# An fp32 path for the first two expert units of each layer in a four-layer network, with the router between them

### Which function is being tuned?

```python
logits = xf @ gate_w + gate_b                      # xf: normed tokens, 1024 x 64
top_w, top_i = jax.lax.top_k(logits, 2)            # the softmax stands before or behind it
for e in range(8):
    h = jax.nn.gelu(xf @ W1[e] + b1[e], approximate=False)
    out = out + w_dense[:, e:e + 1] * (h @ W2[e] + b2[e])
```

### What does the change do?

Units 0 and 1 of each expert part take the normed tile and the loaded W1 in fp32, one product per half with 64 contracted rows (`up_straight`); the later units go as before (`up_split`). The router's product goes between unit 0 and unit 1, and the `busy` products in front of unit 0 go. The first unit is handed to Gelu whole, in layers 1 to 3 the tanh for the routing follows it. In layer 0 the second tanh moves from unit 1 to unit 2, and the tanhs come behind the eviction of a unit's result. The search for the first maximum compares the shifted values with zero and multiplies by the rank in one instruction instead of two. In layers 1 to 3 `split(k, l)` and `route(l)` become `route(k, l)`.

```diff
@@ -271,6 +271,8 @@
 
         TRANSPOSE_AT = 3
 
+        STRAIGHT = 2
+
         SUM_ON_POOL = 5
 
         NORM_TAIL = [5, 4, 4, 4, 4, 4, 4, 4, 4]
@@ -322,17 +324,48 @@
             def experts(l, k):
 
                 fc, base = fc_of[l], unit_base[l]
-                if l:
-                    pe.wait_ge(S["ln_out"], 2 * k + 2)
+                units = NE * fc
+
+                def router():
+                    if l == 0:
+                        pe.wait_ge(S["ones_set"], 1)
+                        pe.wait_ge(S["routed"], 2)
+                        mm(bank[7][:, 0:INNER * 16], ones[:, :], routed[:, :], start=True, stop=True)\
+                            .then_inc(S["route_logits0"], 1)
+                        return
                     pe.wait_ge(S[f"l{l}_loaded"], 16)
                     for i in range(TILES):
                         last = mm(bank[7][:, i * 16:(i + 1) * 16], tile(normed[k], i), P(f"l{l}", "router"),
                                   start=True, stop=True)
                     last.then_inc(S["route_logits"], 1)
-                busy(1 if l else 8, bank[0][:, :])
-                pe.wait_ge(S[f"w1_split{l}"], 2)
-                pe.wait_ge(S[f"w2_loaded{l}"], 16)
-                units = NE * fc
+
+                def up_straight(u):
+
+                    e, f = divmod(u, fc)
+                    at = e * HIDDEN[l] + f * 128
+                    if u == 0:
+                        pe.wait_ge(S["ln_out"], 2 * k + 2)
+                    for h in range(HALVES):
+                        r = slice(64 * h, 64 * h + 64)
+                        last = mm(both[u % 2][:, h * 512:(h + 1) * 512], stage[l][r, at:at + 128], normed[k][r, :],
+                                  start=True, stop=True)
+                    last.then_inc(S["moe_hidden"], 1)
+
+                def up_split(u):
+
+                    e, f = divmod(u, fc)
+                    at = e * HIDDEN[l] + f * 128
+                    pe.wait_ge(S["moe_gelu"], base + u - 1)
+                    if u == STRAIGHT:
+                        pe.wait_ge(S[f"w1_split{l}"], 2)
+                        pe.wait_ge(S["split_lo"], 4 * l + 4)
+                        pe.wait_ge(S["split_hi0"], 2 * l + 2)
+                        pe.wait_ge(S["split_hi1"], 2 * l + 2)
+                    for h in range(HALVES):
+                        out = both[u % 2][:, h * 512:(h + 1) * 512]
+                        mm(out, w1_hi[l][:, at:at + 128], split_x[h][:, :], start=True, stop=False)
+                        last = mm(out, w1_lo[l][:, at:at + 128], split_x[h][:, :], start=False, stop=True)
+                    last.then_inc(S["moe_hidden"], 1)
 
                 def wide_at(e):
 
@@ -371,21 +404,13 @@
                             last.then_inc(S["moe_y_first"], 1)
                     last.then_inc(S["moe_y"], 1)
 
+                pe.wait_ge(S[f"w1_loaded{l}"], 16)
                 for u in range(units):
-                    e, f = divmod(u, fc)
-                    if u >= 2:
-                        pe.wait_ge(S["moe_gelu"], base + u - 1)
-                    at = e * HIDDEN[l] + f * 128
-                    for h in range(HALVES):
-                        out = both[u % 2][:, h * 512:(h + 1) * 512]
-                        if u == 0:
-                            pe.wait_ge(S["split_lo"], 4 * l + 2 * h + 2)
-                            pe.wait_ge(S[f"split_hi{h}"], 2 * l + 2)
-                        mm(out, w1_hi[l][:, at:at + 128], split_x[h][:, :], start=True, stop=False)
-                        last = mm(out, w1_lo[l][:, at:at + 128], split_x[h][:, :], start=False, stop=True)
-                        if l and h == 0 and u == 0:
-                            last.then_inc(S["moe_half"], 1)
-                    last.then_inc(S["moe_hidden"], 1)
+                    (up_straight if u < STRAIGHT else up_split)(u)
+                    if u == 0:
+                        router()
+                    if u == 1:
+                        pe.wait_ge(S[f"w2_loaded{l}"], 16)
                     wides(u, False)
                     if u:
                         down(u - 1)
@@ -430,9 +455,6 @@
                 last.then_inc(S["l0_mixed"], 1)
 
             norm(1, x[1], x_ready(1))
-            pe.wait_ge(S["ones_set"], 1)
-            pe.wait_ge(S["routed"], 2)
-            mm(bank[7][:, 0:INNER * 16], ones[:, :], routed[:, :], start=True, stop=True).then_inc(S["route_logits0"], 1)
             experts(0, 1)
             norm(2, total, lambda j: pe.wait_ge(S["l0_term"], 2 * (NE - 1) + j + 1))
 
@@ -723,23 +745,18 @@
                     if u >= 3:
                         sc.wait_ge(S["moe_y"], base + u - 2)
 
-                    by_halves = l and u == 0
-                    for cut in (slice(0, 512), slice(512, 1024)) if by_halves else (slice(0, 1024),):
-                        if by_halves and cut.start == 0:
-                            sc.wait_ge(S["moe_half"], l)
-                        else:
-                            sc.wait_ge(S["moe_hidden"], base + u + 1)
-                        last = act(hidden[u % 3][:, cut], both[u % 2][:, cut], ACT.Gelu,
-                                   bias=P(f"l{l}", "e_b1")[:, e * fc + f:e * fc + f + 1])
-                        if by_halves and cut.start == 0:
-                            between(-1)
-                    last.then_inc(S["moe_gelu"], 1)
-                    between(u)
+                    sc.wait_ge(S["moe_hidden"], base + u + 1)
+                    act(hidden[u % 3][:, :], both[u % 2][:, :], ACT.Gelu,
+                        bias=P(f"l{l}", "e_b1")[:, e * fc + f:e * fc + f + 1]).then_inc(S["moe_gelu"], 1)
+                    if l:
+                        between(u)
                     e = u // fc - 1
                     if u and u % fc == 0 and (l == 0 or e < NE - 2):
                         sc.wait_ge(S["moe_y"], base + u)
                         act(y_sb[e], bank[4 + e % 2][:, :], ACT.Identity, bias=P(f"l{l}", "e_b2")[:, e:e + 1])\
                             .then_inc(S["moe_y_sb"], 1)
+                    if l == 0:
+                        between(u)
                 if l:
 
                     sc.wait_ge(S["moe_wide"], NE * l)
@@ -748,7 +765,7 @@
 
             def route_exp(l):
                 def step(u):
-                    if u < 0:
+                    if u == 0:
                         sc.wait_ge(S["route_shift"], l)
                         tanh_half(rt["exp"][:, :], rt["shifted"][:, :]).then_inc(S["route_exp"], 1)
                 return step
@@ -774,8 +791,8 @@
             split(1, 0)
 
             def image_routing(u):
-                if u in (-1, 1, 3):
-                    n = (-1, 1, 3).index(u)
+                if u in (-1, 2, 3):
+                    n = (-1, 2, 3).index(u)
                     sc.wait_ge(S["l0_exp_in"], n + 1)
                     a_in, a_out = (("shifted", "prob"), ("shifted2", "prob2"), ("shifted3", "exp3"))[n]
                     tanh_half(l0[a_out][:, :], l0[a_in][:, :]).then_inc(S["l0_exp"], 1)
@@ -904,21 +921,19 @@
                 for j in range(INNER):
                     norm_chunk(k, j)
 
-            def split(k, l):
+            def split_low(k, l, j):
 
                 for h in range(HALVES):
-                    for j in range(INNER):
-                        ve.wait_ge(S[f"split_hi{h}"], 2 * l + j + 1)
-                        here, other = slice(64 * h, 64 * h + 64), slice(64 - 64 * h, 128 - 64 * h)
-                        TT(chunk(split_x[h], j)[other, :], chunk(normed[k], j)[here, :], chunk(split_x[h], j)[here, :],
-                           ALU.subtract).then_inc(S["split_lo"], 1)
-
-            def first_of(values, peak, n, rank, out):
+                    ve.wait_ge(S[f"split_hi{h}"], 2 * l + j + 1)
+                    here, other = slice(64 * h, 64 * h + 64), slice(64 - 64 * h, 128 - 64 * h)
+                    TT(chunk(split_x[h], j)[other, :], chunk(normed[k], j)[here, :], chunk(split_x[h], j)[here, :],
+                       ALU.subtract).then_inc(S["split_lo"], 1)
+
+            def first_at_peak(below, n, rank, out):
 
                 c = lambda name: rt[name][:, 0:n]
                 s = lambda name: rs_[name][:, 0:n // 8]
-                st.link(TT(g8(c("eq")), g8(values), spread_to(peak, 8), ALU.is_equal))
-                st.link(TT(c("r"), c("eq"), rank[:, 0:n], ALU.mult))
+                st.link(STT(c("r"), below, 0.0, rank[:, 0:n], ALU.is_equal, ALU.mult))
                 st.link(rmax(s("at"), g8(c("r"))))
                 st.link(TT(g8(out), g8(c("r")), spread_to(s("at"), 8), ALU.is_equal))
 
@@ -933,9 +948,11 @@
                 st.link(V.reciprocal(rt["inverse"][:, 0:n], rt["less"][:, 0:n]))
                 st.link(STT(t, t, 1.0, rt["inverse"][:, 0:n], ALU.add, ALU.mult))
 
-            def route(l):
+            def route(k, l):
 
                 p = f"l{l}"
+                for j in range(INNER):
+                    split_low(k, l, j)
                 ve.wait_ge(S["route_logits"], l)
```

(19 more changed lines are left out.)

### What does the profiler show before the change?

One profiled execution on the slowest core, in us unless ns is written; L12 is line 12 of the kernel. 1 busy time (PEld: TensorE's weight loads), 2 busy tenths in 40 slices (PEclk: granted clock), 3 DMA queues, 4 the chain that ended last, 5 costly groups with the idle time before them and its releaser, 6 DMA issues.

```text
span 206.4 us, 3091 instructions
## 1 busy us (share of the span) xinstructions
PE 195.5 (95%) x1120; PEld 91.2 (44%) x1120; DVE 126.8 (61%) x367; ACT 127.7 (62%) x213; POOL 42.5 (21%) x60
## 2 busy tenths in 40 slices
PE   7998999999999998999999999999999998699995
PEld 3654222348876764322222354533224496242222
DVE  0467879957641824954436348496475688677555
ACT  2626688646345683866667550498676684588763
POOL 7743000000000000102974000020750022020570
DMA  6999400000000000000000000000000000000001
GB/s 214 353 412 406 156 2 0 0 0 3 2 3 0 3 0 0 0 5 0 0 0 0 0 0 3 0 0 0 0 6 2 0 0 3 0 0 0 0 0 54
DMA packets 3119, 8.40 MB, mean 41 GB/s; under 512 B 550, under 2 KB 1072, under 8 KB 2976
## 3 DMA queue, kind: packets, MB, share of 16 engines
q1 hardware_dynamic: 2736, 7.60, 9.8%
q0 software_dynamic: 224, 0.46, 0.7%
q10 hardware_dynamic: 144, 0.13, 0.3%
HBM read 7.94 MB, written 0.26 MB: 40 GB/s over the span
## 4 chain that ended last, share of the span: by engine, by line
PE 79%; DVE 11%; ACT 7%; issue 2%; DVEq 0%; ACTq 0%
PE bank L367 18%; PE banks L384 9%; PE banks L295 8%; PE banks L385 7%; PE banks L560 6%; PE bank L306 4%; PE bank L300 4%; ACT hidden L732 3%; PE bank L348 3%; PE banks L521 2%; PE banks L502 2%; PE bank L617 2%; PE bank L485 2%; PE bank L329 2%; ACT rstd L694 1%
## 5 line engine op out<-in xcount | busy, mean ns | idle before, releaser
L732 ACT ACTIVATE hidden<-banks,pack_l 128x1024 f32<-128x1024 f32 (+1 forms) x43 | 44.9, 1053 | 19.5 <-PE banks L385 19.0
L367 PE MATMUL bank<-hidden,w 128*64 128x512 f32 (+1 forms) x160 | 41.4, 596 | 1.3 <-ACT hidden L732 1.3
L295 PE MATMUL banks<-idle_work 128*128 128x512 bf16 x123 | 31.7, 392 | 1.2 <-DVE idle_work L1015 1.2
L384 PE MATMUL banks<-split_x,w_hi 128*128 128x512 f16 x80 | 30.7, 384 | 0.0
L385 PE MATMUL banks<-split_x,w_lo 128*128 128x512 f16 x80 | 30.3, 379 | 0.0
L1457 POOL CAST split_x<-normed 64x256 f16<-64x256 f32 x8 | 3.9, 495 | 97.5 <-DVE normed L901 95.2
L384 PEld LDWEIGHTS banks<-split_x,w_hi 128*128 128x128 f16 x80 | 7.7, 97 | 27.2 <-issue 12.0
L690 ACT ACTIVATE squares<-bank 128x256 f32<-128x256 f32 x18 | 6.9, 383 | 20.8 <-PE bank L300 20.6
L295 PEld LDWEIGHTS banks<-idle_work 128*128 128x128 bf16 x123 | 12.2, 104 | 15.8 <-issue 4.4
L1466 POOL TENSOR_TENSOR total<-total,term 128x512 f32<-128x512 f32 x12 | 17.6, 1465 | 2.6 <-DVE term L992 2.0
L367 PEld LDWEIGHTS bank<-hidden,w 128*64 128x64 f32 x160 | 7.9, 134 | 18.7 <-issue 13.6
(11 more groups left out here) (316 smaller groups left out, 321.1 us busy)
## 6 DMA issues: line engine op xcount, KB each, us to landing
w_stage<-in_w SPq DMA_DIRECT2D x3, 512.0 KB, 13.8
w_stage<-in_w SPq DMA_DIRECT2D x1, 1024.0 KB, 11.1
conv<-in_conv SPq DMA_DIRECT2D x1, 800.0 KB, 8.2
w<-in_w SPq DMA_DIRECT2D x3, 256.0 KB, 14.0
w<-in_w SPq DMA_DIRECT2D x1, 512.0 KB, 11.1
toeplitz<-in_toeplitz SPq DMA_DIRECT2D x1, 512.0 KB, 11.7
gauss<-in_gauss SPq DMA_DIRECT2D x1, 512.0 KB, 12.9
pack_l<-in_pack_l SPq DMA_DIRECT2D x1, 373.5 KB, 14.9
```

The source lines that it names most:

```text
L295: mm(out, idle_work[:, 0:128], idle_work[:, 0:cols], start=True, stop=True)
L367: last = mm(out[64 * h:64 * h + 64, cut], w2[l][:, (f * NE + e) * CH:(f * NE + e + 1) * CH], hidden[v % 3][:, h * 512 + cut.start:h * 512 ...
L384: mm(out, w1_hi[l][:, at:at + 128], split_x[h][:, :], start=True, stop=False)
L732: last = act(hidden[u % 3][:, cut], both[u % 2][:, cut], ACT.Gelu, bias=P(f"l{l}", "e_b1")[:, e * fc + f:e * fc + f + 1])
```

### How fast was the old version?

| what | value |
|---|---|
| time, median of 3 runs | 209.7 us (209.54 to 209.79) |
| profiled execution: own time / span | 208.21 us / 206.4 us |
| granted TensorE clock, mean | 1.0 |
| TensorE (PE) busy | 195.5 us, 95% of the span |
| VectorE (DVE) busy | 126.8 us, 61% |
| ScalarE (ACT) busy | 127.7 us, 62% |
| GpSimd (POOL) busy | 42.5 us, 21% |
| chain that ended last | PE 79%, DVE 11%, ACT 7%, issue 2% |

### What did the forecast say?

TensorE was taken to set the pace in the expert parts once the first down begins, so its start counts. Four layers at 0.3 us gave 1.2 us, less 0.1 us: about 208.6 us, range 207.8 to 209.7.

### What happened to the run time?

New time over old: 0.9928, so faster.

| what | before | after |
|---|---|---|
| time, median of 5 runs | 209.79 us (209.54 to 210.1) | 208.48 us (207.7 to 208.65) |
| ratio after / before, 95% interval | | 0.9928 (0.9905 to 0.995) |
| profiled execution: own time / span | 208.21 / 206.4 us | 208.65 / 206.8 us |

The change is faster by 1.3 us in the medians, 1.0 to 2.0 us by the interval. The profiled execution of before is one of its shortest (its median is 1.6 us longer), so the two spans don't tell the gain; the stretches inside the traces do.

What follows compares the result with a forecast made beforehand.

Steps and rivals of the forecast that it cites:

- the wait for the table load and the low parts and Gelu in halves: Layer 1, kernel before: with router (1.07 us) and first unit, these lie between normed tile (83.00) and first down (86.41).
- The two halves of an fp32 unit overlap: Units 0 and 1: two 512-column products on different row halves run at the same time, about 1.01 us a unit.
- the warned way to a slower kernel: fp32 halves don't overlap, a unit takes 1.7 us, layers 1 to 3 lose 1.1 us each: 212.7 us; slower 0.10.
- The first down waits for TensorE and not for Gelu: Layer 1: hidden values ready at 85.9, before TensorE is free for the first down at about 86.1.
- 0.3 us for each of layers 1 to 3: Expert parts: first down sooner, after unit 0, router and unit 1 of 1.01 + 1.07 + 1.01 us; gain 0.3 us per layer.
- 0.1 us lost at layer 2's transposes: Layer 2: routing starts 0.4 us later, is 0.25 us shorter; parts come just in time, some 0.1 us may be lost.
- 0.3 us for layer 0: First down 1.3 us sooner, but weighted sum bounds, routing about 0.4 us later, 0.71 us slack before norm; 0.3 us gained.
- The shorter search: Routing chain in layers 1 to 3: 0.25 us shorter, after starting 0.4 us later; no gain counted for it.

### Why was the prediction right, and where its sizes were off?

The forecast was 208.6 us, 1.1 us less than before; measured were 208.48 us and a gain of 1.3 us in the medians, 1.1 us inside the traces. That the sum came out so well is in part luck: three of its terms were off, and the misses cancel (0.3 us too much for layers 1 to 3 together, 0.15 us too little for layer 0, 0.1 us taken off for a loss that did not come).

**Main cause.** Unit 0 in fp32 needs no low parts of the split, so TensorE can begin it as soon as the normed tile is there, and the router's product fills TensorE's time while ScalarE loads its table and runs Gelu on unit 0. Each of layers 1 to 3 reaches its first down product 3.26 us behind the normed tile instead of 3.47 us, and all behind it keeps its length, because TensorE sets the pace there: 0.64 us in three layers. Layer 0 brings 0.45 us, out of slack behind its experts. Within the change both parts are needed in layers 1 to 3: with the router put back ahead of unit 0 the distance was 3.51 us, no better than before. With the fp32 units taken out and the rest of the change kept it was 4.32 us and the kernel took 217.7 us, part of it through a lower clock.

**What was not isolated.** The forecast named the wait for the table load and the low parts and Gelu in halves as what stood ahead of the first down, and left out the routing's tanh. It stood between the two halves of Gelu, on the chain of the kernel before:

```profile
84.82 0.69 ACT hidden L732
...
85.53 0.26 ACT rt_exp L714
85.78 0.58 ACT hidden L732
```

The change also moved this tanh behind Gelu. An estimate from these rows and from the timeline, where the second half of Gelu starts at 85.69: with that move alone the hidden values would be ready 0.16 to 0.26 us sooner, and TensorE would be about free for them, as the last product of unit 1 started at 85.87 and such products stand 0.22 us apart. That is about as much as the 0.21 us of the whole change. No run moved the tanh alone in the kernel before, and none put the router behind a unit 0 that goes through the split. So the runs show what the gain rests on inside the change, and not that the kernel before needed the fp32 path to get it.

**The two halves of an fp32 unit overlap: right.** The forecast took 1.01 us for a unit, from eight products of half the columns in 2.03 us. It was 1.13 us for unit 0 and 1.06 us for unit 1. With both halves made to use the same rows a unit took 1.91 to 1.95 us and the kernel 219.8 us, so the warned way to a slower kernel was real, and larger than the 212.7 us named for it: the unit was longer than the 1.7 us named, and the granted clock fell to 0.50 as well, which cost 5.8 us. The Trainium skill, TensorEngine Tiling (Array Packing), section Tiling Modes, has two tiles of 64 rows by 128 columns that can work in parallel; the traces agree, 1.06 to 1.13 us against 1.91 to 1.95 us.

**The first down waits for TensorE and not for Gelu: right.** Hidden values were ready at 86.89, the first down started at 87.28. When unit 1 alone was made shorter by sending it through the split, in layers 1 to 3, the first down came 0.19 us sooner.

**0.3 us for each of layers 1 to 3: too much, it was 0.21 us.** This is the term that was mis-sized. The row of products took 3.18 us (1.13 + 0.99 + 1.06) where the forecast summed 3.09 us, and it began 0.15 us behind the normed tile, where the router had begun 0.06 us behind it (the down's record starts 0.07 us before the row's end, which gives the 3.26 us).

**0.1 us lost at layer 2's transposes: it did not come.** The forecast read the parts as just in time for the transposes, from the wait of the transposes' weight load; but in the kernel before the parts were ready at 142.62 and the first transpose started at 143.25, 0.63 us later, behind a down product. In the kernel after, the parts came 0.23 us later behind the normed tile (7.95 us against 7.72 us: a start 0.50 us later less a search 0.27 us shorter) and the down 0.21 us sooner, which left 0.18 us. From the first down to the next norm's first product layer 2 took 18.10 us in both kernels. The limit was near: with the first down another 0.19 us sooner (unit 1 through the split in layers 1 to 3), 0.1 us was lost there.

**0.3 us for layer 0: too little, it was 0.45 us, and by the mechanism named.** The first down came 1.28 us sooner (1.3 us forecast), and 0.83 us of it was given back, since the weighted sum on VectorE starts 14.32 us behind the normed tile instead of 14.07 us and runs without a gap, and the split of the convolution weights behind it now ends just as the norm begins. So the gain is the 0.71 us of slack between that split and the norm less the later start of the sum. The forecast had that start 0.4 us later; it was 0.25 us. Part of it can be the moved second tanh, which waited 0.25 us on ScalarE in the kernel after (0.04 us before). It matters more once the routing comes sooner: with the router put ahead of unit 0 this tanh had its input at 26.64, but waited behind an eviction until 27.59, and the layer ended 0.05 us sooner only. What the tanh's place costs by itself wasn't run. The layer's gain needs no new path at all: the kernel before with four instead of eight products without use behind layer 0 gained 0.70 us there (208.8 us against 209.69 us). What the kernel before left unused was that those products held TensorE until the norm's first product at 40.06, while the sum was ready at 39.61. The two together were not run.

**The shorter search: no term of the gain, right.** Alone in the kernel before it changed nothing that can be measured (ratio 0.9996, 0.9965 to 1.0027); in the change it takes back part of the router's later place.

### What carries over to other kernels?

A detour around a preparation step pays only for what then moves into the freed time: here, with Gelu whole, the fp32 units gained nothing until the router's product stood behind the first of them. Look first for small things on the chain that could simply stand elsewhere, as the tanh between the two halves of Gelu, though its move by itself was not timed here. Use the slower path for as few units as the wait needs, here one and not two, and look at what the next engine waits for. Where a stage's end is held by products without use, count them again after every change ahead of them; and before two products are put on separate halves of the rows, make sure that they really go to different halves, since the pair cost 1.1 us that way and 1.9 us on the same half.

### What did the runs show of the hardware?

**The granted clock can fall while TensorE is busy.** With products of 64 rows on one half only, and the router's 16-column products between them, the granted clock went from 1.00 to 0.50 (1.2 GHz) with TensorE busy for 3.75 of the 4 us before, and stayed below 1.00 for some 6 us. The same products in layer 1 left it at 1.00, so the cause is open. In that kernel the stretches with a lower clock cost about as much as the longer products themselves (5.8 us against 5.9 us). With the fp32 units taken out, 2.58 us of idle time in layer 0 were followed by 0.50 too.

**Part of the scatter between executions lies at the start, and part in layer 3's mixer.** Profiled executions of kernels with the same start differ there: eleven equal products without use took 3.92 us in before and 4.87 us in after, the start of the chain in order of time. Before:

```profile
1.19 3.92 PE banks L295 x11
5.11 0.45 PE bank L300 x2
```

and after:

```profile
1.19 4.87 PE banks L297 x11
6.06 1.50 PE bank L302 x4
```

The granted clock is listed as 1.00 in these stretches, although 4.87 us for eleven products is twice the 0.22 us that one takes later; that a lower clock made them longer is read from their times alone. The Trainium skill, TensorE: Matmul & The Clock Gate, section Part 1: The HAM clock gate, says that the moment at which the clock rises varies between runs of the same kernel. The times agree with that, 3.92 to 4.88 us over eight profiled executions of kernels with this start; the granted clock as listed doesn't show it. A second place lies in layer 3's mixer: in the kernel before with the shorter search alone, TensorE was idle for over half of a stretch and the clock fell behind it. In the profiled execution of before the same code was idle as long, and the clock stayed at 1.00; with the fall, the mixer took 1.0 us longer.

```profile
177.00:179.00 2.00, 0.83 (x3) 0.46 (x4) 1.80 (x8) 1.24 (x1) 0.00 (x0) 1.00 0.00 0
179.00:181.00 2.00, 2.00 (x6) 1.17 (x6) 0.79 (x2) 0.36 (x1) 0.00 (x0) 0.55 0.00 0
```

These two places are worth up to 1.5 us and 1.0 us, as much as the change. Differences of a tenth of a microsecond are to be read from the stretches between two events of the trace, which repeat within 0.02 us where the granted clock is 1.00.
